# A Mamba, cross-attention and mixture-of-experts layer: first accumulation on ScalarE, small one-hot steps, mask on GpSimd, expert weights queued earlier, new order of steps

## The chip, the cores and the metric

One core of one Trainium2 chip. The metric is the device time of one execution in microseconds; for the kernel before, the median of three runs is 1736.03 us (1730.58 to 1737.15).

## The reference, cut to what matters

The input x has 32 sequences of 128 tokens of 256 values. Three sublayers follow each other, each on a layer norm and added to x:

```python
x_dbl = x_conv @ W_x                      # after x @ W_in, a causal convolution of 4 taps and SiLU
dt = sigmoid(dt_low @ W_dt + b_dt) * (DT_MAX - DT_MIN) + DT_MIN
def step(h, inp):                         # 512 channels x 16 states, over 128 tokens
    h = exp(dt_t[:, :, None] * A[None]) * h + (dt_t * x_t)[:, :, None] * B_t[:, None, :]
    return (h, jnp.sum(h * C_t[:, None, :], axis=-1))
y = (ys + x_conv * D_param) * silu(z_branch);  return y @ W_out
...
# cross attention, 8 heads, keys and values from ctx_2048, masked
...
top_id = argmax(x @ gate_w); score = sigmoid(max(x @ gate_w))
routed = swiglu of expert top_id on x * score (8 experts)
return shared_swiglu(x) + routed
```

## The kernel before, in words

**Two phases.** Phase A (`phase_a`, `run_groups`) does everything but the routed experts, in eight groups of four sequences (512 tokens). `route_and_run_experts` then reads the one-hot choices back, sorts the tokens by expert on the chip, and runs 39 tiles of 128 tokens through their expert's weights, which lie in the SBUF tensor `shared`.

**The units of phase A.** A group has 64 units: state n of 16 by channel chunk c of 4. Unit i is a chain over five engines. ScalarE writes dA = exp(dt * a) into one of two PSUM banks (L701). GpSimd multiplies u = dtx * B (L913) into a ring of four. VectorE scans h = dA * h + u (L812). TensorE transposes four pieces of h into one of two PSUM banks `hT` (L563). Seven units later (`ACC_LAG`), VectorE adds hT * C into `acc` (L825), or for the first state n = 0 writes it with one TENSOR_SCALAR (L822). Everything is fp32.

**The steps.** The rest of the layer (layer norms, convolution, attention, shared expert, router) is cut into named steps that are woven between the units. Five tables, PE_SLOT, ACT_SLOT, DVE_SLOT, POOL_SLOT and SP_SLOT, give each step a slot within a window of 64 units. They set only the order in each engine's instruction stream; semaphores set the time. SP_SLOT orders the DMA queue's stream, where every wait holds up all that stands behind it. Most steps of group g run in the window of group g + 1, so the last group has a tail with no units to weave.

Steps that matter here, with their lines: `y` transposes `acc` (TensorE L413) and VectorE adds x_conv * D to it (L732); `z` is the gate (tanh L580, VectorE L727); `yz` multiplies both on GpSimd (L857); `o`, `xo`, `dn` add a projection to the residual x1 (L748, L746); `cm` multiplies the context by the mask on GpSimd (L861); `mb` turns the mask into `mask_neg`, which `scores` adds on TensorE (L724); `lg` picks the expert on VectorE (L780 to L788); `xs` scales the tokens on GpSimd (L900). On the DMA queue `bb` broadcasts rows of B (L378), `xs`, `base` and `oh` store tokens, residual and one-hot (L385, L390, L382), and `xres` loads the next residual (L361).

**The expert weights.** Three loads of 4 MB each (L398) go into `shared`, where phase A keeps its rings and half of its double buffers. They stand in the DMA queue at slot UNITS + ACC_LAG:

```python
if slot == UNITS + ACC_LAG:
    sp.wait_ge(S["acc_done"], UNITS)
    wait_full(sp, "o", 1, GROUPS - 2)
    for dst, src in last_loads:
        sp.dma_start(dst, src).then_inc(S["last_loaded"], 16)
```

Of the kernel before, what the change touches and what calls it, by code (L numbers as in the profile page):

```python
# [25 lines left out]
P = 128  # L26
# [40 lines left out]
PE_SLOT = {("z0", 0): -21, ("z", 0): -21, ("z0", 1): -13, ("z", 1): -13, ("y", 0): 0, ("y", 1): 0, ("y", 2): 0,  # L67
# [13 lines left out]

ACT_SLOT = {("m1.0", 0): -16, ("m1.1", 0): -15, ("z", 0): -13, ("m1.2", 0): -10, ("m1", 0): -9, ("v1.0", 0): -7,
# [18 lines left out]

DVE_SLOT = {("z", 0): -13, ("z", 1): -5, ("y", 0): 6, ("y", 1): 6, ("y", 2): 7, ("z", 2): 8, ("y", 3): 9,
# [6 lines left out]

POOL_SLOT = {("nm1", 0): -6, ("ln1", 0): 7, ("yz", 0): 10, ("yz", 1): 10, ("yz", 2): 11, ("yz", 3): 12,  # L110
# [5 lines left out]

SP_SLOT = {("xin", 0): -91, ("bb", 0): -76, ("bb", 1): -74, ("bb", 2): -72, ("bb", 3): -65, ("bb", 4): -58,
# [3 lines left out]

SHIFT = {name: 1 for name in ("xin", "ln1", "n1", "t1", "xb", "xb0", "m1", "v1", "nm1", "cv", "th", "xc", "xd", "xd0", "ct", "B", "dt", "dx")}
SHIFT.update({name: 0 for name in ("src", "cm", "mb", "bb")})


def program(table):

    steps = {}
    for window in range(-1, GROUPS + 1):
        for (name, k), slot in table.items():  # L130
# [1148 lines left out]
```

## Time and profile before

| | |
|---|---|
| median of 3 runs | 1736.03 us (1730.58 to 1737.15) |
| the profiled execution | 1737.43 us, its span 1735.7 us |
| busy, share of the span | TensorE 78%, VectorE 71%, GpSimd 62%, ScalarE 53% |
| VectorE's scans (L812) | 512, from 71.7 to 1260.4 us |
| DMA | 91.42 MB, 52 GB/s over the span |
| chain that ended last | the 39 expert tiles on TensorE, back to 1479 us; the earlier stages are read apart |

The shares are averages over four stages: a start of 71 us, the units from there to some 1263 us, the tail of the last group to 1400 us with the weights' loads behind it to 1438 us, and the experts to the end. A busy time counts an instruction from start to end, and two neighbours on VectorE overlap by some 0.1 us, so what an instruction costs its engine is the distance between starts.

### The profile page before, as it was taken

What the parts mean: (1) busy time and instruction counts of PE and PEld (TensorE: products, weight loads), DVE (VectorE), ACT (ScalarE), POOL (GpSimd) and SP (SyncE); (2) the same over time, 40 slices, a digit from 0 to 9 for tenths busy, and PEclk for the clock granted to TensorE, in tenths of its full rate; (3) what the DMA queues carried; (4) which work ended last, traced back from release to release, by engine and by line L of the source; (5) the groups of instructions that cost most, each with busy time, mean ns of one, the idle gap of its engine ahead of it and who ended that gap; (6) DMA issues with size and microseconds to landing.
All of it is one profiled execution on the core that took longest, in us unless ns stands there. A gap on an engine that the chain in (4) does not pass through costs nothing. (4 is left out here: it accounts for less than half of the span.)

```text
span 1735.7 us, 23416 instructions
## 1 busy us (share of the span) xinstructions
PE 1347.7 (78%) x6718; PEld 898.6 (52%) x6718; DVE 1234.5 (71%) x1695; ACT 911.9 (53%) x2119; POOL 1077.2 (62%) x924
## 2 busy tenths in 40 slices
PE   2366796897889799888968987986795723999996
PEld 1143464565556456555645664664563413555554
DVE  0399999899999999999998999999951113222222
ACT  3566469538846973794597369537615200222221
POOL 2789888678787877878787778676620001343442
PEclk9667698998999799989989998998896765999998
DMA  4112110220202121011212010221110081122222
GB/s 145 43 37 80 43 31 32 68 61 31 69 19 73 38 65 59 31 55 39 67 43 63 31 55 19 69 65 34 44 37 1 0 277 47 32 42 43 43 43 30
DMA packets 66347, 91.42 MB, mean 53 GB/s; under 512 B 10256, under 2 KB 37904, under 8 KB 66224
## 3 DMA queue, kind: packets, MB, share of 16 engines
q1 hardware_dynamic: 58736, 79.70, 14.4%
q0 software_dynamic: 7488, 10.23, 3.7%
q8 instruction: 59, 0.97, 0.2%
q14 instruction: 64, 0.52, 0.1%
HBM read 75.75 MB, written 14.16 MB: 52 GB/s over the span
## 5 line engine op out<-in xcount | busy, mean ns | idle before, releaser
L913 POOL TENSOR_TENSOR shared<-shared 128x512 f32<-128x512 f32 x512 | 643.6, 1272 | 190.4 <-DVE shared L812 111.6
L812 DVE TENSOR_TENSOR_SCAN shared<-bank,shared 128x512 f32<-128x512 f32 x512 | 622.5, 1216 | 29.7 <-ACT bank L701 27.1
L701 ACT ACTIVATE bank<-shared,a_neg 128x508 f32<-128x508 f32 x512 | 353.2, 695 | 268.3 <-DVE shared L812 267.4
L563 PE MATMUL bank<-ident,shared 128*128 128x128 f32 x2048 | 347.2, 305 | 121.9 <-DVE acc L825 99.9
L563 PEld LDWEIGHTS bank<-ident,shared 128*128 128x128 f32 x2048 | 269.0, 157 | 269.5 <-DVE shared L812 154.4
L825 DVE SCALAR_TENSOR_TENSOR acc<-bank,c_tok,acc 128x512 f32<-128x512 f32 x480 | 351.3, 732 | 14.7 <-PE bank L563 14.4
L1117 POOL DMA_INDIRECT out<-e_y,slot x39 | 61.8, 1586 | 140.4 <-DVE e_y L1230 137.5
L1192 ACT ACTIVATE e_xT<-e_bank 128x256 f32<-128x256 f32 x39 | 15.0, 384 | 201.4 <-PE e_bank L1131 201.4
L887 POOL TENSOR_TENSOR shared<-shared 128x508 f32<-128x508 f32 (+2 forms) x96 | 109.4, 1139 | 14.6 <-ACT shared L674 10.1
L1220 DVE SCALAR_TENSOR_TENSOR e_act<-e_th,e_bank 128x512 f32<-128x512 f32 x39 | 26.8, 688 | 108.2 <-ACT e_th L1203 108.2
L622 ACT ACTIVATE sc<-bank,s_nmax 128x128 f32<-128x128 f32 x256 | 91.6, 379 | 17.0 <-DVE s_nmax L764 15.9
L631 ACT ACTIVATE sc<-sc,s_rec 128x128 f32<-128x128 f32 x256 | 87.0, 425 | 0.0
L413 PE MATMUL bank<-ident,sc 128*128 128x128 f32 x256 | 50.8, 339 | 46.4 <-ACT sc L631 42.7
L1148 PE MATMUL e_bank<-shared,e_xT 128*128 x156 | 77.5, 620 | 5.1 <-issue 4.2
L408 PE MATMUL bank<-xn1T,w_in 128*128 128x512 f32 x128 | 76.5, 707 | 4.3 <-ACT sc L622 4.3
L1165 PE MATMUL e_bank<-shared,e_actT 128*128 x312 | 73.8, 379 | 0.8 <-ACT e_actT L1209 0.8
L408 PE MATMUL bank<-shared,w_in 128*128 128x512 f32 x128 | 70.0, 661 | 5.0 <-ACT sc L622 4.3
L1155 PE MATMUL e_bank<-shared,e_xT 128*128 x156 | 73.4, 593 | 0.0
L1165 PEld LDWEIGHTS e_bank<-shared,e_actT 128*128 128x128 f32 x312 | 59.2, 190 | 25.2 <-issue 19.2
L413 PEld LDWEIGHTS bank<-ident,sc 128*128 128x128 f32 x256 | 36.5, 173 | 59.9 <-issue 55.8
L996 POOL DMA_INDIRECT e_x<-xs,slot x39 | 38.7, 992 | 46.0 <-DVE slot L1099 31.2
L408 PE MATMUL bank<-xnT,sh_gate 128*128 128x512 f32 x128 | 63.5, 623 | 2.8 <-ACT xnT L572 2.8
(176 smaller groups left out, 2288.7 us busy)
## 6 DMA issues: line engine op xcount, KB each, us to landing
shared<-b_rows SPq DMA_DIRECT2D x128, 256.0 KB, 3.2
ctx_at<-in_ctxT SPq DMA_DIRECT2D x8, 1024.0 KB, 7.0
shared<-in_x SPq DMA_DIRECT2D x8, 512.0 KB, 3.8
x<-in_x SPq DMA_DIRECT2D x8, 512.0 KB, 3.9
xs<-xn SPq DMA_DIRECT2D x8, 512.0 KB, 3.1
out<-x SPq DMA_DIRECT2D x8, 512.0 KB, 3.3
shared<-in_rt_gate SPq DMA_DIRECT2D x1, 4096.0 KB, 15.7
shared<-in_rt_up SPq DMA_DIRECT2D x1, 4096.0 KB, 26.1
```

What stands on the lines that cost most here:

```text
L408: return nc.tensor.matmul(out, lhsT, rhs, start=first, stop=last)
L413: ins = nc.tensor.transpose(out[:, b * P:(b + 1) * P], src(b), m.ident[:])
L563: ins = nc.tensor.transpose(m.hT[i % HT_BANKS][:, c * P:(c + 1) * P], m.h[:, n % H_RING, c, b * P:(b + 1) * P], m.ident[:])
L622: ins = nc.scalar.activation(m.sc[:, k % ATT_RING, b * P:(b + 1) * P], bank("s", k, g)[:, b * P:(b + 1) * P], ACT.Exp, bias=m.small["nmax" ...
L631: ins = nc.scalar.activation(sc, sc, ACT.Copy, scale=m.small["rec"][:, k * GB + b:k * GB + b + 1])
L701: nc.scalar.activation(m.dA[i % DA_RING].rearrange("p (b t) -> p b t", b=GB)[:, :, 1:P], m.dt[g % 2][:, c, :].rearrange("p (b t) -> p b t" ...
L812: nc.vector.tensor_tensor_scan(m.h[:, n % H_RING, c, :], m.dA[i % DA_RING], m.u[:, i % U_RING, :], 0.0, ALU.mult, ALU.add).then_inc(S["h_r ...
L825: stt(m.acc[:, b, :], m.hT[i % HT_BANKS][:], cn, m.acc[:, b, :], ALU.mult, ALU.add).then_inc(S["acc_done"], 1)
L887: tt(cv[:, :, j:P], cv[:, :, j:P], tap[:, :, 0:P - j], ALU.add).then_inc(S["conv_done"], 1)
L913: tt(m.u[:, i % U_RING, :], m.dtx[g % 2][:, c, :], m.bb[:, n % B_RING, :], ALU.mult).then_inc(S["u_ready"], 1)
L1148: ins = nc.tensor.matmul(g_bank[j % 2][:], xT[:, j % 2, k, :], w_gate[:, bass.ds(e * (KD * FF) + k * FF, FF)], start=(k == 0), stop=(k == ...
L1165: ins = nc.tensor.matmul(y_bank[:, 0:D], actT[:, j % 2, k, :], w_down[:, bass.ds(e * (KF * D) + k * D, D)], start=(k == 0), stop=(k == KF ...
```

## The change

It does five things.

1. For n = 0 the scaled copy hT -> acc leaves VectorE and becomes an ACTIVATE Copy with a scale on ScalarE, in ScalarE's stream at the same lag of 7 units. VectorE's first addition then waits for all four.
2. `lg` loses its three TENSOR_TENSOR instructions on 128 x 32. Four SCALAR_TENSOR_TENSOR of 128 x 8 read the logits from PSUM and do both the compare and the product; four TENSOR_SCALAR of 128 x 8 make the one-hot.
3. `mb` moves from VectorE to GpSimd, with a new semaphore that TensorE's `scores` wait for.
4. The expert weights' loads stand in the DMA queue ahead of the last group's three stores.
5. The five tables of slots are new. Of their changes the text speaks of `cm` on GpSimd (73 to 63), of `dx` (55, 63, 64, 66 to 58, 59, 64, 65), and of `mb` (VectorE 55 to GpSimd 69).

```diff
-POOL_SLOT = {("nm1", 0): -6, ("ln1", 0): 7, ("yz", 0): 10, ("yz", 1): 10, ("yz", 2): 11, ("yz", 3): 12,
+POOL_SLOT = {("nm1", 0): 2, ("yz", 0): 10, ("yz", 1): 11, ("yz", 2): 13, ("yz", 3): 14, ("ln1", 0): 14,
...
+            loads_at = UNITS + min(SP_SLOT[step] for step in (("xs", 0), ("base", 0), ("oh", 0)))
+            assert SP_SLOT["xres", 0] < loads_at - UNITS
             for slot in range(FIRST_SLOT, LAST_SLOT):
-                if slot == UNITS + ACC_LAG:
+                if slot == loads_at:
                     sp.wait_ge(S["acc_done"], UNITS)
...
                 if not second:
+                    pe.wait_ge(S["mask_neg"], g + 1)
                     for j in range(HC):
...
+                i = slot - ACC_LAG
+                if 0 <= i < UNITS and i % SLOTS < KI:
+                    g, b = i // SLOTS, i % KI
+                    act.wait_ge(S["hT_ready"], i + 1)
+                    wait_read(act, "ct", 0, g)
+                    wait_full(act, "y", KI - 1, g - 1)
+                    nc.scalar.activation(m.acc[:, b, :], m.hT[i % HT_BANKS][:], ACT.Copy, scale=m.c_tok[g % 2][:, b, 0:1]
+                                         ).then_inc(S["acc_done"], 1)
...
-                if name == "mb":
-                    dve.wait_ge(S["mask_in"], 16 * (g + 1))
-                    ts(m.mask_neg[:], m.mask_all[:], 0.0, MASKED, ALU.is_equal, ALU.mult)
...
-                    nc.vector.tensor_tensor(v3("eq"), lg, row("mx"), ALU.is_equal).then_inc(bank_free("lg", 0, g), 1)
+                    for b in range(GB):
+                        ins = stt(v3("eq")[:, b, :], lg[:, b, :], m.small["mx"][:, b:b + 1], m.first[:], ALU.is_equal, ALU.mult)
+                    ins.then_inc(bank_free("lg", 0, g), 1)
                     wait_read(dve, "lg", 0, g)
-                    nc.vector.tensor_tensor(v3("eq"), v3("eq"), first, ALU.mult).then_inc(S["route"], 1)
-                    dve.wait_ge(S["route"], 2 * g + 1)
                     nc.vector.tensor_reduce(m.small["m8"][:], v3("eq"), AX.X, ALU.max).then_inc(S["route"], 1)
-                    dve.wait_ge(S["route"], 2 * g + 2)
-                    nc.vector.tensor_tensor(v3("oh"), first, row("m8"), ALU.is_equal).then_inc(S["onehot"], 1)
+                    dve.wait_ge(S["route"], g + 1)
+                    for b in range(GB):
+                        ins = ts(v3("oh")[:, b, :], m.first[:], m.small["m8"][:, b:b + 1], None, ALU.is_equal)
+                    ins.then_inc(S["onehot"], 1)
...
-                if 0 <= i < UNITS:
+                if 0 <= i < UNITS and i % SLOTS >= KI:
...
+                    dve.wait_ge(S["acc_done"], i - b if n == 1 else i - KI + 1)
+                    stt(m.acc[:, b, :], m.hT[i % HT_BANKS][:], m.c_tok[g % 2][:, b, n:n + 1], m.acc[:, b, :], ALU.mult, ALU.add
+                        ).then_inc(S["acc_done"], 1)
...
+                elif name == "mb":
+                    pool.wait_ge(S["mask_in"], 16 * (g + 1))
+                    ts(m.mask_neg[:], m.mask_all[:], 0.0, MASKED, ALU.is_equal, ALU.mult).then_inc(S["mask_neg"], 1)
```

**VectorE at the boundary between two groups**, in the order of the program. L812 (L820 in the change) is the scan, L780 to L788 (L786 to L795) is the router, L732 (L740) the `y` step. Before:

```order
L780 TENSOR_REDUCE s_mx<-bank 128x4
L782 TENSOR_TENSOR s_eq<-bank,s_mx 128x32
L784 TENSOR_TENSOR s_eq<-s_eq,first 128x32
L786 TENSOR_REDUCE s_m<-s_eq 128x4
L788 TENSOR_TENSOR s_oh<-first,s_m 128x32
L746 SCALAR_TENSOR_TENSOR x<-bank,x 128x512
L732 SCALAR_TENSOR_TENSOR xc_1<-xc_1,d_quarter,bank 128x512 x2
L812 SCALAR_TENSOR_TENSOR shared<-bank,shared 128x512
L822 TENSOR_SCALAR acc<-bank,c_tok 128x512
L732 SCALAR_TENSOR_TENSOR xc_1<-xc_1,d_quarter,bank 128x512
```

Now:

```order
L786 TENSOR_REDUCE s_mx<-bank 128x4
L789 SCALAR_TENSOR_TENSOR s_eq<-bank,s_mx,first 128x8 x4
L792 TENSOR_REDUCE s_m<-s_eq 128x4
L795 TENSOR_SCALAR s_oh<-first,s_m 128x8 x4
L754 SCALAR_TENSOR_TENSOR x<-bank,x 128x512
L740 SCALAR_TENSOR_TENSOR xc_1<-xc_1,d_quarter,bank 128x512
L820 SCALAR_TENSOR_TENSOR shared<-bank,shared 128x512
L740 SCALAR_TENSOR_TENSOR xc_1<-xc_1,d_quarter,bank 128x512 x2
L820 SCALAR_TENSOR_TENSOR shared<-bank,shared 128x512
L740 SCALAR_TENSOR_TENSOR xc_1<-xc_1,d_quarter,bank 128x512
```

The four TENSOR_SCALAR into `acc` are gone, and so are the TENSOR_TENSOR of 128 x 32.

**ScalarE at the same boundary**, around the router's tanh `s_top`. L701 (L704) is dA, L580 (L583) the tanh of `z`, L656 (L659) and L646 are layer norm 1 of the next group. Before:

```order
L660 ACTIVATE s_top<-s_mx 128x4
L701 ACTIVATE bank<-shared,a_neg 128x4x127
L656 ACTIVATE shared<-shared,s_nb,s_rs 128x256
L701 ACTIVATE bank<-shared,a_neg 128x4x127
L580 ACTIVATE th_z<-bank 128x512
L701 ACTIVATE bank<-shared,a_neg 128x4x127
L580 ACTIVATE th_z<-bank 128x512
L656 ACTIVATE shared<-shared,s_nb,s_rs 128x256
L701 ACTIVATE bank<-shared,a_neg 128x4x127
L656 ACTIVATE shared<-shared,s_nb,s_rs 128x256
```

Now:

```order
L713 ACTIVATE acc<-bank,c_tok 128x512
L663 ACTIVATE s_top<-s_mx 128x4
L646 ACTIVATE shared,s_ssq<-shared,s_neg_mean 128x256
L704 ACTIVATE bank<-shared,a_neg 128x4x127
L713 ACTIVATE acc<-bank,c_tok 128x512
L583 ACTIVATE th_z<-bank 128x512
L704 ACTIVATE bank<-shared,a_neg 128x4x127
L713 ACTIVATE acc<-bank,c_tok 128x512
L704 ACTIVATE bank<-shared,a_neg 128x4x127
L713 ACTIVATE acc<-bank,c_tok 128x512
```

The four copies into `acc` (L713) stand between the dA of the next units; the norm steps stand later.

**The DMA queue at the end of phase A**, from the last `xres` load. Before:

```order
L361 DMA x<-in_x 128x4x256
L382 DMA onehot<-s_oh 128x32
L385 DMA xs<-xn 128x4x256
L390 DMA out<-x 128x4x256
L398 DMA shared<-in_rt_gate 128x16x512
L398 DMA shared<-in_rt_up 128x16x512
L398 DMA shared<-in_rt_down 128x32x256
```

Now:

```order
L361 DMA x<-in_x 128x4x256
L400 DMA shared<-in_rt_gate 128x16x512
L400 DMA shared<-in_rt_up 128x16x512
L400 DMA shared<-in_rt_down 128x32x256
L382 DMA onehot<-s_oh 128x32
L385 DMA xs<-xn 128x4x256
L390 DMA out<-x 128x4x256
```

The three loads of weights stand ahead of the last group's three stores, not between them.

## Rows read from the trace of the kernel before

**Rows 1.** Busy time by stretch: us of each engine, instructions, granted TensorE clock, DMA.

```profile
core 0: us, PE busy (x) PEld busy (x) DVE busy (x) ACT busy (x) POOL busy (x), PEclk, DMA share, GB/s
71.00:1263.00 1192.00, 970.42 (x5243) 661.56 (x5244) 1108.85 (x1447) 781.75 (x1800) 933.77 (x790) 0.89 0.15 49
650.00:700.00 50.00, 47.31 (x218) 33.15 (x217) 47.40 (x65) 17.27 (x30) 35.44 (x32) 0.97 0.19 59
700.00:750.00 50.00, 38.21 (x275) 27.06 (x277) 46.08 (x58) 44.27 (x107) 44.18 (x37) 0.92 0.09 27
1263.00:1400.00 137.00, 104.33 (x507) 71.06 (x505) 38.54 (x80) 40.08 (x132) 14.92 (x17) 0.80 0.05 16
1400.00:1438.00 38.00, 0.00 (x0) 0.00 (x0) 0.00 (x0) 0.00 (x0) 0.00 (x0) 0.52 1.02 345
```


**Rows 2.** Groups of VectorE in 71 to 1263: busy us, mean ns, idle before.

```profile
L812 DVE TENSOR_TENSOR_SCAN shared<-bank,shared 128x512 f32<-128x512 f32 x512 | 622.5, 1216 | 29.7 <-ACT bank L701 27.1 <-POOL shared L913 1.0 <-issue 1.0
L825 DVE SCALAR_TENSOR_TENSOR acc<-bank,c_tok,acc 128x512 f32<-128x512 f32 x473 | 346.0, 732 | 13.3 <-PE bank L563 13.3
...
L822 DVE TENSOR_SCALAR acc<-bank,c_tok 128x512 f32<-128x512 f32 x32 | 23.3, 727 | 0.1
...
L784 DVE TENSOR_TENSOR s_eq<-s_eq,first 128x32 f32<-128x32 f32 x6 | 19.2, 3202 | 0.2
...
L788 DVE TENSOR_TENSOR s_oh<-first,s_m 128x32 f32<-128x32 f32 x6 | 5.8, 964 | 0.2
...
L724 DVE TENSOR_SCALAR mask_neg<-mask_all 128x512 f32<-128x512 f32 x8 | 4.1, 512 | 0.0
```


**Rows 3.** Waits of VectorE in 71 to 1263: us, times, longest us.

```profile
DVE shared L812 <- ACT bank L701: 27.1, 27, 5.0
DVE x L748 <- PE bank L408: 14.5, 14, 1.5
DVE acc L825 <- PE bank L563: 13.3, 29, 1.8
DVE s_rec L771 <- ACT sc L622: 12.6, 11, 2.0
DVE x L748 <- DMA x<-in_x: 11.5, 6, 2.4
```


**Rows 4.** Timeline of VectorE at a boundary between groups: start us, us, instruction.

```profile
664.33 0.18 DVE L780 TENSOR_REDUCE s_mx<-bank 128x4 f32<-128x32 f32 x1
...
664.77 3.20 DVE L784 TENSOR_TENSOR s_eq<-s_eq,first 128x32 f32<-128x32 f32 x1
...
669.11 0.68 DVE L746 SCALAR_TENSOR_TENSOR x<-bank,x 128x512 f32<-128x512 f32 x1
...
671.03 1.21 DVE L812 TENSOR_TENSOR_SCAN shared<-bank,shared 128x512 f32<-128x512 f32 x1
672.16 0.72 DVE L822 TENSOR_SCALAR acc<-bank,c_tok 128x512 f32<-128x512 f32 x1
672.80 0.73 DVE L732 SCALAR_TENSOR_TENSOR xc<-xc,d_quarter,bank 128x512 f32<-128x512 f32 x1
...
697.18 0.36 DVE L719 BATCH_NORM_AGGREGATE s_mv<-s_st 128x2 f32<-128x6 f32 x4
```


**Rows 5.** Timeline of GpSimd at the same boundary.

```profile
663.39 4.53 POOL L861 TENSOR_TENSOR ctx_at<-ctx_at,mask_all 128x2048 f32<-128x2048 f32 x1
667.88 1.26 POOL L913 TENSOR_TENSOR shared<-shared 128x512 f32<-128x512 f32 x1
```


**Rows 6.** The mask line L724: duration ns min/median/max.

```profile
L724 DVE TENSOR_SCALAR mask_neg<-mask_all x8: 417/417/1181, 173.1 to 1242.2; 128x512 f32<-128x512 f32 x8
```


**Rows 7.** Groups of ScalarE over the span: scaled copies out of PSUM.

```profile
L674 ACT ACTIVATE shared<-bank,conv_w 128x512 f32<-128x512 f32 x96 | 64.6, 714 | 0.9 <-POOL shared L887 0.9
```


**Rows 8.** Groups of GpSimd over the span.

```profile
L913 POOL TENSOR_TENSOR shared<-shared 128x512 f32<-128x512 f32 x512 | 643.6, 1272 | 190.4 <-DVE shared L812 111.6 <-DMA shared<-b_rows 76.4 <-POOL shared L904 0.2
...
L904 POOL TENSOR_TENSOR shared<-shared 128x512 f32<-128x512 f32 x16 | 20.4, 1276 | 9.4 <-ACT shared L693 9.4
...
L843 POOL TENSOR_TENSOR s_rs<-s_rs,minus_half 128x4 f32<-128x4 f32 x16 | 16.6, 1036 | 1.3
```


**Rows 9.** Timeline of the DMA queue's issues at the end of phase A.

```profile
1292.25 0.37 SPq L361 DMA_DIRECT2D x<-in_x  x1
...
1399.11 0.38 SPq L390 DMA_DIRECT2D out<-x  x1
1399.58 0.45 SPq L398 DMA_DIRECT2D shared<-in_rt_gate  x1
...
1406.47 10.52 SPq L398 DMA_DIRECT2D shared<-in_rt_down  x1
...
1438.61 0.37 SPq L1003 DMA_DIRECT2D oh_all<-onehot  x1
```


**Rows 10.** DMA issues by line: KB each, median us to landing.

```profile
out<-x SPq DMA_DIRECT2D x8, 512.0 KB, 3.3
...
shared<-in_rt_down SPq DMA_DIRECT2D x1, 4096.0 KB, 31.6
```

More of the change, by code:

```diff
@@ L65 @@
 HT_LAG = 5
-PE_SLOT = {("z0", 0): -21, ("z", 0): -21, ("z0", 1): -13, ("z", 1): -13, ("y", 0): 0, ("y", 1): 0, ("y", 2): 0,
[13 rows of a table removed]
-ACT_SLOT = {("m1.0", 0): -16, ("m1.1", 0): -15, ("z", 0): -13, ("m1.2", 0): -10, ("m1", 0): -9, ("v1.0", 0): -7,
[18 rows of a table removed]
-DVE_SLOT = {("z", 0): -13, ("z", 1): -5, ("y", 0): 6, ("y", 1): 6, ("y", 2): 7, ("z", 2): 8, ("y", 3): 9,
[6 rows of a table removed]
-POOL_SLOT = {("nm1", 0): -6, ("ln1", 0): 7, ("yz", 0): 10, ("yz", 1): 10, ("yz", 2): 11, ("yz", 3): 12,
[5 rows of a table removed]
-SP_SLOT = {("xin", 0): -91, ("bb", 0): -76, ("bb", 1): -74, ("bb", 2): -72, ("bb", 3): -65, ("bb", 4): -58,
[3 rows of a table removed]
+PE_SLOT = {("z0", 0): -25, ("z", 0): -24, ("z0", 1): -13, ("z", 1): -12, ("y", 0): 0, ("y", 1): 0, ("y", 2): 0,
[13 rows of a table added]
+ACT_SLOT = {("z", 0): -15, ("m1.0", 0): -10, ("z", 1): -3, ("m1.1", 0): -1, ("m1.2", 0): 1, ("m1", 0): 1,
[18 rows of a table added]
+DVE_SLOT = {("z", 0): -15, ("z", 1): -3, ("y", 0): 6, ("y", 1): 7, ("y", 2): 7, ("y", 3): 8, ("z", 2): 9,
[6 rows of a table added]
+POOL_SLOT = {("nm1", 0): 2, ("yz", 0): 10, ("yz", 1): 11, ("yz", 2): 13, ("yz", 3): 14, ("ln1", 0): 14,
[5 rows of a table added]
+SP_SLOT = {("xin", 0): -84, ("bb", 0): -76, ("bb", 1): -71, ("bb", 2): -70, ("bb", 3): -63, ("bb", 4): -62,
[3 rows of a table added]
 SHIFT = {name: 1 for name in ("xin", "ln1", "n1", "t1", "xb", "xb0", "m1", "v1", "nm1", "cv", "th", "xc", "xd", "xd0", "ct", "B", "dt", "dx")}
@@ L721, in step @@
             def step(name, k, g):
-                if name == "mb":
-                    dve.wait_ge(S["mask_in"], 16 * (g + 1))
-                    ts(m.mask_neg[:], m.mask_all[:], 0.0, MASKED, ALU.is_equal, ALU.mult)
-                elif name == "z":
+                if name == "z":
                     dve.wait_ge(S["z_tanh"], KI * g + k + 1)
@@ L777, in step @@
                     v3 = lambda t: m.small[t][:].rearrange("p (b e) -> p b e", e=E)
-                    row = lambda t: m.small[t][:].unsqueeze(2).broadcast_to([P, GB, E])
-                    first = m.first[:].unsqueeze(1).broadcast_to([P, GB, E])
                     nc.vector.tensor_reduce(m.small["mx"][:], lg, AX.X, ALU.max).then_inc(S["top_logit"], 1)
                     dve.wait_ge(S["top_logit"], g + 1)
-                    nc.vector.tensor_tensor(v3("eq"), lg, row("mx"), ALU.is_equal).then_inc(bank_free("lg", 0, g), 1)
+                    for b in range(GB):
+                        ins = stt(v3("eq")[:, b, :], lg[:, b, :], m.small["mx"][:, b:b + 1], m.first[:], ALU.is_equal, ALU.mult)
+                    ins.then_inc(bank_free("lg", 0, g), 1)
                     wait_read(dve, "lg", 0, g)
-                    nc.vector.tensor_tensor(v3("eq"), v3("eq"), first, ALU.mult).then_inc(S["route"], 1)
-                    dve.wait_ge(S["route"], 2 * g + 1)
                     nc.vector.tensor_reduce(m.small["m8"][:], v3("eq"), AX.X, ALU.max).then_inc(S["route"], 1)
-                    dve.wait_ge(S["route"], 2 * g + 2)
-                    nc.vector.tensor_tensor(v3("oh"), first, row("m8"), ALU.is_equal).then_inc(S["onehot"], 1)
+                    dve.wait_ge(S["route"], g + 1)
+                    for b in range(GB):
+                        ins = ts(v3("oh")[:, b, :], m.first[:], m.small["m8"][:, b:b + 1], None, ALU.is_equal)
+                    ins.then_inc(S["onehot"], 1)
                 elif name == "g":
@@ L814, in _ @@
                 i = slot - ACC_LAG
-                if 0 <= i < UNITS:
+                if 0 <= i < UNITS and i % SLOTS >= KI:
                     g, n, b = i // SLOTS, i % SLOTS // KI, i % KI
                     dve.wait_ge(S["hT_ready"], i + 1)
-                    cn = m.c_tok[g % 2][:, b, n:n + 1]
-                    if n == 0:
-                        wait_read(dve, "ct", 0, g)
-                        wait_full(dve, "y", KI - 1, g - 1)
-                        ts(m.acc[:, b, :], m.hT[i % HT_BANKS][:], cn, None, ALU.mult).then_inc(S["acc_done"], 1)
-                    else:
-                        dve.wait_ge(S["acc_done"], i - KI + 1)
-                        stt(m.acc[:, b, :], m.hT[i % HT_BANKS][:], cn, m.acc[:, b, :], ALU.mult, ALU.add
-                            ).then_inc(S["acc_done"], 1)
+                    dve.wait_ge(S["acc_done"], i - b if n == 1 else i - KI + 1)
+                    stt(m.acc[:, b, :], m.hT[i % HT_BANKS][:], m.c_tok[g % 2][:, b, n:n + 1], m.acc[:, b, :], ALU.mult, ALU.add
+                        ).then_inc(S["acc_done"], 1)
                 for name, k, g in dve_steps.get(slot, ()):
@@ L915, in _ @@
                     step(name, k, g)
-A_SEMS = ("neg_mean", "ssq1", "sum1", "bias_added", "normed", "rec_ready", "acc_done", "b_stored", "bank_free0", "bank_free1", "bank_free2", "bank_free3", "bank_full", "base_stored",
+A_SEMS = ("mask_neg", "neg_mean", "ssq1", "sum1", "bias_added", "normed", "rec_ready", "acc_done", "b_stored", "bank_free0", "bank_free1", "bank_free2", "bank_free3", "bank_full", "base_stored",
           "bb0", "bb1", "bb2", "bn2", "bn3", "cm_done", "conv_done", "ctx_in", "cv_tanh", "dA_ready",
```

90 rows, old and new, of tables (ACT_SLOT, DVE_SLOT, PE_SLOT, POOL_SLOT) are left out of this document.

## The prediction

> **What bounds the kernel now.** I read the busy time by stretch first [rows 1]. In the units, 71 to 1263 us, VectorE is busy for 1108.9 of 1192 us, TensorE for 970.4, GpSimd for 933.8 and ScalarE for 781.8: VectorE bounds this stage, and what leaves it is worth time there. The other engines have room on the mean, but not everywhere: ScalarE is at 44.3 of 50 us from 700 to 750 (the softmax), though at 17.3 around the boundary between groups, 650 to 700. From 1263 to 1400 us, the tail of the last group, VectorE works for 38.5 of 137 us, and a saving on it is worth next to nothing. From 1400 to 1438 us no engine works at all while DMA moves 345 GB/s: the expert weights, with nothing beside them.
>
> Next the groups of VectorE [rows 2]. Scans and additions are nearly all of its time. Three lines that the change touches stand out: L822, 32 times 727 ns; L784, 3202 ns for 32 elements a partition; L788, 964 ns for as many. The waits [rows 3] come to 79.0 us in their five largest lines, most of it for ScalarE and TensorE, each wait at most 5.0 us long. The timeline of a boundary [rows 4] gives what an instruction costs: the scan starts at 671.03 and the next at 672.16, so 1.13 us, and L822 0.64 us (to 672.80), less than its duration. It also shows the router at its worst: from 664.33 to 669.11, 4.78 us, VectorE picks experts. GpSimd's timeline [rows 5] says why. Its product `cm` runs from 663.39 to 667.92, and L784, which starts at 664.77, ends at 667.97, with it. VectorE's short instruction waits inside its own duration.
>
> **The change, part by part.** I sum against the profiled execution, 1737.43 us; the median of 1736.03 is 1.4 us lower.
>
> *First accumulation.* 32 instructions of L822 leave VectorE at 0.64 us each: 20.5 us, all in the bounding stage. ScalarE gets 32 scaled copies from PSUM. It has none of this form in these rows; the nearest is the scaled copy L674, 714 ns [rows 7], so 32 x 0.71 = 22.8 us more on an engine with 410 us of idle in the stage. The copies stand between the dA of units 8 to 11, and dA runs at most two units ahead of the scan. Behind each copy therefore wait dA, then the scan. Per unit ScalarE then has dA, the copy and a tanh of `z`: at some 0.6 to 0.7 each 2 us at most, against 1.13 us of scan and 0.6 of a `y` or `z` step on VectorE. The lead of two units pays for that with little left over.
>
> *One-hot.* The new form is a reduce, four small instructions, a reduce, four small ones. A reduce of this size takes 0.18, four independent instructions of 128 x 2 took 0.36 us together (L719 [rows 4]). That makes 0.2 + 0.4 + 0.2 + 0.4 = 1.2, with the gaps 1.3 us. The gain is 4.8 - 1.3 = 3.5 us for each of the six groups whose L784 lies in the stage [rows 2]: 21.0 us. The lower bound for the gain takes 0.18 for each small one, 1.9 us in all: 17 us. The other two groups decide in the tail, where VectorE has time: nothing. That the new steps do not wait for GpSimd is part of this. The first four read the logits in PSUM. The last four read SBUF with one tensor, as L724 does, whose seven instances of eight took 417 ns for 512 elements and one 1181 [rows 6]: it waited 0.76 us once. And `cm`, the long one, now stands seven units before the router instead of beside it.
>
> The Trainium skill ("SBUF — State Buffer", section "Who interferes with whom") states that VectorE with two SBUF inputs contends with a GpSimd instruction that reads SBUF, that a tensor_scalar can take the shared ports in its fast mode too, and that whoever comes first holds them to its end. The trace agrees for L784, which ended with `cm`. By that rule the four new TENSOR_SCALAR may each be held; that is a rival below.
>
> *Mask.* Eight instructions of L724, 4.1 us less 0.08 of overlap each: 3.5 us off VectorE. GpSimd takes them; its full-size product is 1.27 us [rows 8], a copy-like form on one input is not shown, so 0.2 to 1.3 us each, at most 10 us in a stage where it idles for 258. TensorE's `scores` gain a wait for it, but the mask is made in slot 69 and read 18 units later, some 30 us: nothing.
>
> *Weights.* The loads now follow the `xres` load of the last group, issued at 1292.25 [rows 9]. The last load landed 38.5 us after the first was issued (1399.58; 1406.47 + 31.6 [rows 10] = 1438.1). So they are in by about 1335 us, under the tail, which has 60 us left by then. Behind them on the queue stand only the stores of the last group's tokens, choices and residual, which come at the end of the tail (the residual's at 1399.11); the queue is held for some 17 us of issue. They land in the SBUF of the unit rings, which nothing uses once the last accumulation is done. Phase A then ends with the residual's store: issued 1399.11, 0.4 to issue, 3.3 to land [rows 10], and the 0.5 us that lay between the last landing and the next phase: 1403.3 in place of 1438.6 [rows 9]. That is 35.3 us. If the store is slower the end moves by that alone; a load that took twice its time would still be hidden.
>
> *New order.* This has no row of its own. Two places are worse than before, and I bound them. First, GpSimd has within slots 58 to 65 eight products of a unit, the four `dx` (1.28 each [rows 8]), norm factors and `cm` (4.53): 8 x 1.27 + 4 x 1.27 + 4.5 + some 1.7 for the norm factors (one takes 1.04 [rows 8], three are small) = 21.4 us, against some 16 us in which VectorE does its eight units, and a lead of three to four units, 5 us. That leaves some 0.5 to 1 us that the scan waits. Before, `cm` stood where VectorE was held by it anyway. Second, at the boundary layer norm 1 now follows the fourth `yz` on GpSimd, and ScalarE's norm steps wait for it in front of a dA: again 0 to 1 us. I put both at 1.2 us a group, 8 us for seven. On the other side, the old waits [rows 3] may fall; there is no row that says so, and I take them as they are. The start before 71 us I leave alone too.
>
> **Sum:** 35.3 + 20.5 + 21.0 + 3.5 - 8 = 72.3; 1737.4 - 72.3 = 1665 us, 4.1% under the median. The stages: units end near 1226, phase A near 1366, the experts take what they took.
>
> **Rivals.**
>
> *The order takes back more.* ScalarE, full in the softmax [rows 1], or TensorE, at 970 us in a stage that shrinks to 1155, makes VectorE wait as it gets faster: a saved 45 us becomes 10. For it: VectorE already waits 27.1 us for dA and 13.3 for transposes [rows 3]. Against: most of the savings lie at the boundary, where ScalarE idles [rows 1]. 1737.4 - 35.3 - 10 = 1692 us. Chance 0.17.
>
> *The order gives.* No loss of 8 us, and 20 of the 79 us of waits go: 1737.4 - 35.3 - 45 - 20 = 1637 us. For it: the waits repeat in each group at the same places, so one moved step removes six or seven. Against: some of them are chains, as the store and load of the residual (11.5 us). Chance 0.13.
>
> *The small steps are held.* Each of the four TENSOR_SCALAR of the one-hot falls behind a product of GpSimd: 4 x 1.27 x 6 = 30 us at the most, and 1695 us; with every second one held, 1680. That is the rule on the shared ports above at its full price. For it: the one mask of 1181 ns [rows 6], L788's 964. Against: the four follow each other at once, and after a unit's product GpSimd has to wait for `y`. Chance 0.06.
>
> *Slower.* ScalarE's copy waits for the last `y` of the previous group and for hT, and holds dA behind it; the scan, then h, then hT wait in a ring. For no gain at all the boundaries must lose 80 us more than the sum has, 10 us for each of eight groups, 2.5 us per copy; for slower by 0.5%, 1745 us, some 11 us a group. The last `y` is four short transposes behind the `dn` step, and the copies come one a unit, so I see 1 us, not 10. Chance 0.02. That the weights' loads do not move is excluded by the order of the queue; that they run no earlier would need a late `xres`, which is itself needed by the last group.
>
> **How the numbers follow.** The forecast has 0.60, with 1650 to 1680 us as its own range; the four rivals above have 0.17, 0.13, 0.06 and 0.02; the last 0.02 is for no difference. The range 1643 to 1695 us takes in the forecast, the held steps, half of the second rival and more than half of the first. A measurement of this kernel can tell 0.5%, about 9 us, from no change: faster 0.95, within it 0.03, slower 0.02.
>
> **What would show it.** No idle stretch of 38 us before the experts, and weights' loads issued near 1256 us, right behind `xres`; the one-hot's part of VectorE below 1.5 us, with no instruction of 3 us; 480 additions and no TENSOR_SCALAR into `acc` on VectorE; the units' stage shorter by 37 us; VectorE's waits for dA up by less than 1.5 us a group. Wrong would be: waits of VectorE above 100 us in the stage, small steps of 0.5 us or more, or a tail longer than 137 us.

## The result and the profile after

The changed kernel takes 1622.82 us (median of four, 1621.81 to 1623.91), the kernel before 1735.84 beside it: ratio 0.9354, 95% interval 0.9334 to 0.9375. It gains 113 us where the prediction had 71, and lies outside its range. The profiled execution took 1621.81 us, 115.6 less than that of before.

Busy time by stretch of the changed kernel, from the first scan to the end of the last, and from there to the experts:

```profile
core 0: us, PE busy (x) PEld busy (x) DVE busy (x) ACT busy (x) POOL busy (x), PEclk, DMA share, GB/s
72.80:1182.10 1109.30, 934.06 (x5229) 635.98 (x5230) 1063.09 (x1435) 794.77 (x1839) 946.57 (x800) 0.93 0.16 52
1182.10:1323.80 141.70, 107.12 (x521) 72.67 (x519) 41.22 (x92) 40.57 (x133) 16.20 (x18) 0.81 0.31 108
```

Read the same way, the units of the kernel before last from 71.7 to 1261.6 us:

```profile
71.70:1261.60 1189.90, 969.02 (x5237) 660.69 (x5238) 1107.55 (x1446) 780.45 (x1797) 933.08 (x790) 0.89 0.15 49
```

That is 1189.9 us, VectorE busy for 1107.6 and idle for 82.3. After it is 1109.3, 1063.1 and 46.2. So the stage is 80.6 us shorter: 44.5 of work and 36.1 of waits. The start is 1.1 us longer, the way from the last scan to the experts 35.3 us shorter (177.0 to 141.7), the experts 0.8 (297.1 to 296.3): together 115.6.

The groups of VectorE in 71 to 1183 us and one router of the changed kernel on VectorE's timeline, against [rows 2] and [rows 4]:

```profile
L820 DVE TENSOR_TENSOR_SCAN shared<-bank,shared 128x512 f32<-128x512 f32 x512 | 621.1, 1213 | 19.2 <-ACT bank L704 15.2 <-POOL shared L918 1.7 <-issue 1.5
L795 DVE TENSOR_SCALAR s_oh<-first,s_m 128x8 f32<-128x8 f32 x24 | 3.8, 227 | 0.2
L789 DVE SCALAR_TENSOR_TENSOR s_eq<-bank,s_mx,first 128x8 f32<-128x8 f32 x24 | 3.8, 220 | 0.2
```

```profile
629.70 0.18 DVE L786 TENSOR_REDUCE s_mx<-bank 128x4 f32<-128x32 f32 x1
629.92 0.63 DVE L789 SCALAR_TENSOR_TENSOR s_eq<-bank,s_mx,first 128x8 f32<-128x8 f32 x4
630.58 0.19 DVE L792 TENSOR_REDUCE s_m<-s_eq 128x4 f32<-128x32 f32 x1
630.80 0.63 DVE L795 TENSOR_SCALAR s_oh<-first,s_m 128x8 f32<-128x8 f32 x4
631.34 0.68 DVE L754 SCALAR_TENSOR_TENSOR x<-bank,x 128x512 f32<-128x512 f32 x1
```

The router takes 1.64 us (629.70 to 631.34) where it took 4.78. No instruction of it is held.

VectorE's waits in the units, the counterpart of [rows 3]:

```profile
DVE shared L820 <- ACT bank L704: 15.2, 31, 4.4
DVE acc L827 <- PE bank L566: 8.6, 18, 1.9
DVE x L756 <- PE bank L410: 5.9, 6, 1.0
DVE x L756 <- DMA x<-in_x: 5.6, 6, 1.2
DVE s_nmax L772 <- PE bank L410: 3.9, 7, 0.6
DVE shared L820 <- POOL shared L918: 1.7, 3, 1.2
...
DVE s_rec L779 <- ACT sc L625: 1.3, 5, 0.3
```

The five lines of before, 79.0 us, are 36.6 now. The wait for s_rec has all but gone. That for GpSimd's product, where the prediction feared up to 1 us a group, is 1.7 us in all.

The DMA queue at the end of phase A, against [rows 9]:

```profile
1213.59 0.37 SPq L361 DMA_DIRECT2D x<-in_x  x1
1214.06 0.79 SPq L400 DMA_DIRECT2D shared<-in_rt_gate  x1
...
1320.32 0.38 SPq L390 DMA_DIRECT2D out<-x  x1
1323.84 0.36 SPq L1008 DMA_DIRECT2D oh_all<-onehot  x1
```

The weights are issued 0.5 us behind `xres`, and from the last store to the experts' first load only 3.5 us pass.

### The profile page after: what moved, and what is told of

The parts are those of the page before. It is cut to its first block and busy times, and to the rows that moved or that the text cites. A ratio compares the mean times of both kernels' runs of the same rounds, so it can differ in the third digit from the quotient of the medians.

```text
span 1620.1 us, 23456 instructions
## 1 busy us (share of the span) xinstructions
PE 1315.6 (81%) x6718; PEld 874.9 (54%) x6718; DVE 1191.5 (74%) x1695; ACT 923.6 (57%) x2151; POOL 1090.8 (67%) x932
## 5 line engine op out<-in xcount | busy, mean ns | idle before, releaser
L820 DVE TENSOR_TENSOR_SCAN shared<-bank,shared 128x512 f32<-128x512 f32 x512 | 621.1, 1213 | 19.2 <-ACT bank L704 15.2
L704 ACT ACTIVATE bank<-shared,a_neg 128x508 f32<-128x508 f32 x512 | 359.7, 706 | 157.3 <-DVE shared L820 157.0
L566 PE MATMUL bank<-ident,shared 128*128 128x128 f32 x2048 | 326.9, 293 | 101.9 <-DVE acc L827 88.2
L566 PEld LDWEIGHTS bank<-ident,shared 128*128 128x128 f32 x2048 | 257.0, 151 | 238.7 <-DVE shared L820 135.3
L415 PE MATMUL bank<-ident,sc 128*128 128x128 f32 x256 | 46.1, 310 | 60.4 <-ACT sc L634 57.1
L843 POOL TENSOR_SCALAR s_rs<-s_mv 128x4 f32<-128x4 f32 x16 | 3.7, 233 | 121.1 <-DVE s_mv L730 121.1
L410 PE MATMUL bank<-shared,w_in 128*128 128x512 f32 x128 | 76.1, 712 | 8.8 <-ACT sc L625 8.0
L415 PEld LDWEIGHTS bank<-ident,sc 128*128 128x128 f32 x256 | 32.2, 157 | 70.8 <-issue 66.1
```

The lines of the kernel that those rows point to most:

```text
L410: return nc.tensor.matmul(out, lhsT, rhs, start=first, stop=last)
L566: ins = nc.tensor.transpose(m.hT[i % HT_BANKS][:, c * P:(c + 1) * P], m.h[:, n % H_RING, c, b * P:(b + 1) * P], m.ident[:])
L704: nc.scalar.activation(m.dA[i % DA_RING].rearrange("p (b t) -> p b t", b=GB)[:, :, 1:P], m.dt[g % 2][:, c, :].rearrange("p (b t) -> p b t" ...
L820: nc.vector.tensor_tensor_scan(m.h[:, n % H_RING, c, :], m.dA[i % DA_RING], m.u[:, i % U_RING, :], 0.0, ALU.mult, ALU.add).then_inc(S["h_r ...
```

## The experiments

Ratios are to the kernel before on the same chip; brackets are 95% intervals. The experiments ran on several chips, on which the medians of the kernel before lie between 1734.07 and 1736.87 us, so a difference between two medians is good to some 3 us at best. "Busy" and "idle" are VectorE's, from the first scan to the end of the last. Where an experiment keeps the old form of a step, only that step's code is the old one.

**1. The weights alone**, in the kernel before:

```diff
-                if slot == UNITS + ACC_LAG:
+                if slot == loads_at:
```

> The kernel before with the expert weights' loads queued ahead of the last group's stores, nothing else. Both theories: the 35 us between the last residual store and the experts' phase go, 1736 - 35 = 1701 us (1698 to 1704), VectorE's units untouched (last scan near 1260 us). If early loads disturbed the tail, it would be above 1706.

1695.85 us, ratio 0.9774 [0.9742, 0.9806]. In the trace the last store is issued at 1400.81 and the experts' load at 1404.37, against 1438.61 [rows 9]: 34.2 us. The medians differ by 39.8, the profiled executions by 33.8; the median lies 2 us below the expected range, and the 35 us lie within the interval (34 to 45 us). The term holds.

**2. The tables alone**, all five new, with the old code (`mb` on VectorE at slot 55, weights late):

> The kernel before with the five new tables of slots alone (mask still on VectorE). Theory 'the order removed the waits': VectorE's waits in the units fall from 83 to about 46 us, and L784 loses its 3.2 us stalls because the context product no longer stands beside it (some 15 us): 1736 - 36 - 15 = 1685 us (1675 to 1695). Rival 'the waits fell because VectorE had less to do': the waits stay near 80 us and the time is 1715 to 1725.

1681.15 us, 0.9691 [0.9660, 0.9722]. The order alone gives 55 us, where the prediction had it cost 8. Its units:

```profile
71.80:1210.30 1138.50, 945.04 (x5227) 643.42 (x5228) 1089.57 (x1445) 779.31 (x1807) 932.35 (x792) 0.91 0.17 51
```

Busy falls from 1107.6 to 1089.6 us: with `cm` elsewhere, the old product L784 takes 417 ns on the mean of all eight, where it took 2449. Idle falls from 82.3 to 48.9.

**3. The code alone**: first accumulation, one-hot, mask and weights in the old order (`mb` added to GpSimd's slot 69).

> The kernel after with the five old tables (mask on GpSimd in slot 69). Theory 'order': weights 35, first accumulation 20, mask 3, one-hot 9 to 21 (the context product again runs beside the small steps and may hold them), waits as before: 1657 to 1670 us. Rival 'less work on VectorE removes waits by itself': 1620 to 1635 us, waits of VectorE below 55 us.

1695.33 us, 0.9773 [0.9742, 0.9804], the same as the weights alone. Three edits for which the prediction had 45 us give nothing in the old order, and both expectations are missed. Its units:

```profile
72.00:1260.80 1188.80, 969.21 (x5237) 662.16 (x5238) 1085.71 (x1436) 797.10 (x1829) 947.98 (x798) 0.89 0.16 49
```

Busy falls by 21.9 us and idle grows by 20.8. Two places show why. First the one-hot's group in the units:

```profile
L795 DVE TENSOR_SCALAR s_oh<-first,s_m 128x8 f32<-128x8 f32 x24 | 24.1, 1066 | 0.2
```

Beside `cm` the small steps are held as L784 was: 24.1 us for 24, against 3.8 for 24 after. Of the four at 662 us, the first lasts 2519 ns, to the end of `cm`, the second to the end of GpSimd's next product, and the other two are short. Second the boundary, where TensorE, ScalarE and VectorE show:

```profile
669.64 3.62 PE L410 MATMUL bank<-sh_down,kv_act 128*128 128x256 f32 x16
```

```profile
674.59 0.69 ACT L713 ACTIVATE acc<-bank,c_tok 128x512 f32<-128x512 f32 x1 [2.38 <-PE bank L566]
675.45 0.60 ACT L583 ACTIVATE th_z<-bank 128x512 f32<-128x512 f32 x1 [0.17 <-PE bank L410]
```

```profile
676.08 0.69 DVE L735 SCALAR_TENSOR_TENSOR th_z<-th_z,bank 128x512 f32<-128x512 f32 x1 [0.83 <-ACT th_z L583]
677.15 1.22 DVE L820 TENSOR_TENSOR_SCAN shared<-bank,shared 128x512 f32<-128x512 f32 x1 [0.38 <-ACT bank L704]
```

TensorE is at the second half of `dn`; ScalarE's fourth copy waits 2.38 us for hT; the tanh of `z` behind it is late, and VectorE waits for that. VectorE's waits for th_z rise from 1.1 us to 15.0:

```profile
DVE th_z L735 <- ACT th_z L583: 15.0, 13, 1.7
```

**4. The first accumulation back on VectorE**, in the changed kernel:

```diff
-                    nc.scalar.activation(m.acc[:, b, :], m.hT[i % HT_BANKS][:], ACT.Copy, scale=m.c_tok[g % 2][:, b, 0:1]
-                                         ).then_inc(S["acc_done"], 1)
...
+                        ts(m.acc[:, b, :], m.hT[i % HT_BANKS][:], cn, None, ALU.mult).then_inc(S["acc_done"], 1)
```

> The kernel after with the first accumulation back on VectorE. 32 x 0.64 = 20.5 us more work on the bounding engine: 1623 + 20 = 1643 us (1639 to 1648). If the copies on ScalarE held back dA in exchange, it would be less than 15 us slower.

1647.43 us, 0.9513 [0.9478, 0.9548]: 24.6 us more. Busy rises by 20.6 us, the prediction's 20.5 (32 x 0.64), idle by 4.9.

**5. The old one-hot back**, in the changed kernel:

```diff
-                    for b in range(GB):
-                        ins = ts(v3("oh")[:, b, :], m.first[:], m.small["m8"][:, b:b + 1], None, ALU.is_equal)
-                    ins.then_inc(S["onehot"], 1)
+                    nc.vector.tensor_tensor(v3("oh"), first, row("m8"), ALU.is_equal).then_inc(S["onehot"], 1)
```

> The kernel after with the old one-hot (three TENSOR_TENSOR of 128 x 32). My forecast's price, 21 us for the small steps, gives 1644 us. New theory 'the place of the context product did it, not the small steps': with that product away from the router, L784 took 417 ns on the mean in the tables-alone kernel, so nothing is lost: 1617 to 1626 us.

1625.38 us, 0.9339 [0.9305, 0.9373]: no difference beyond the noise. The small steps themselves are worth nothing once `cm` is away.

**6. The mask back on VectorE** (slot 55), in the changed kernel:

> The kernel after with the mask back on VectorE (its slot 55). Forecast's price 3.5 us: 1626. In the tables-alone kernel the mask line took 1208 ns on the mean, held behind GpSimd: 8 x 1.1 = 9 us: 1632 us. GpSimd in turn is free of 8 x 1.95 us, which gives at most 2 us back. So 1624 to 1634.

1628.74 us, 0.9368 [0.9342, 0.9394]. The median is 5.9 us higher, the ratio 2.4 us, and the intervals overlap: a loss is not clear of the noise. The units of the profiled execution are 7.0 us longer. Its line takes more than the 512 ns of [rows 2] (first row); GpSimd's takes more than the bound of 1.3 us (second, changed kernel):

```profile
L735 DVE TENSOR_SCALAR mask_neg<-mask_all 128x512 f32<-128x512 f32 x8 | 9.9, 1236 | 0.9 <-DMA mask_all<-in_mask 0.9
```

```profile
L867 POOL TENSOR_SCALAR mask_neg<-mask_all 128x512 f32<-128x512 f32 x8 | 15.6, 1948 | 0.7
```

**7 and 8. `cm` alone moved**, in the kernel before and in the kernel of experiment 3:

```diff
-             ("cm", 0): 73,
+             ("cm", 0): 63,
```

> The kernel before with one step moved: the context product on GpSimd from slot 73 to 63. Theory 'place of the product': L784 falls from 2450 to about 400 ns, 6 x 3 = 18 us less VectorE work; if the stage keeps it, 1736 - 18 = 1718 us. Theory 'in the old order saved work turns into waits', as the code-alone kernel shows: VectorE's busy time falls by 18 us, the time by less than 5.

> The code of the change in the old order (1695 us) with the context product in slot 63. The small steps of the one-hot, 899 ns each there, fall to 220 ns: 20 us less VectorE work. Theory 'place': 1675 us. Theory 'old order turns savings into waits': 1690 to 1697 us.

1716.54 us, 0.9876 [0.9829, 0.9924], and 1680.04, 0.9662 [0.9636, 0.9688]. Busy falls by 20.7 and 18.3 us, with one slot changed; the times fall by 20 and 15. In the first, L784 is:

```profile
L784 DVE TENSOR_TENSOR s_eq<-s_eq,first 128x32 f32<-128x32 f32 x8 | 3.3, 416 | 0.3
```

**9. `cm` alone moved back**, in the changed kernel:

> The changed kernel, with only cm put back from slot 63 to 73, beside the router. Theory (place of cm decides what the short VectorE steps cost): the small one-hot steps are held again (mean of the four some 600 to 900 ns in place of 269, the other small additions of the router about 1 us), and the time rises by 13 to 20 us, to about 1636 to 1643. Rival (in the new order VectorE has slack at that place, since its waits for TensorE and ScalarE fill what the hold takes): the time stays within 4 us of 1623.

1652.03 us, 0.9532 [0.9510, 0.9553]: 29 us more, above what I expected. Its one-hot group and its units:

```profile
L795 DVE TENSOR_SCALAR s_oh<-first,s_m 128x8 f32<-128x8 f32 x24 | 24.0, 1065 | 0.2
```

```profile
71.50:1209.30 1137.80, 951.60 (x5227) 653.43 (x5228) 1083.11 (x1435) 796.09 (x1839) 947.26 (x800) 0.90 0.16 51
```

Busy is up by 20.0, idle by 8.5: acc's waits go from 8.6 to 19.6 us. Part of that may be spread between executions, as experiment 5, with the same order and as fast as the changed kernel, has 15.7 us on that line.

This leaves 57 us, 1680.04 to 1622.82, for the rest of the order (53 by the ratios). With the old code the same rest is worth 35 us, 1716.54 (experiment 7) to 1681.15 (experiment 2): the other 22 are work that the code edits save and the old order turns into waits. VectorE's waits in the kernel with all code changes and `cm` at 63:

```profile
DVE shared L820 <- ACT bank L704: 28.9, 29, 5.0
DVE x L756 <- PE bank L410: 16.8, 14, 1.5
DVE acc L827 <- PE bank L566: 14.9, 32, 2.2
DVE s_rec L779 <- ACT sc L625: 12.6, 11, 2.0
DVE x L756 <- DMA x<-in_x: 12.3, 6, 3.1
DVE th_z L735 <- ACT th_z L583: 11.6, 13, 1.5
```

97.1 us; the changed kernel has 36.9 on the same six lines (th_z: 0.3). Three steps on these waits were moved one at a time.

**10. The reciprocals later**, in the kernel before:

```diff
-            ("s", 1): 29, ("r", 0): 30, ("s", 2): 30, ("r", 1): 31, ("s", 3): 32, ("r", 2): 32, ("r", 3): 34,
+            ("s", 1): 29, ("s", 2): 30, ("r", 0): 31, ("s", 3): 32, ("r", 1): 33, ("r", 2): 35, ("r", 3): 37,
```

> The kernel before, with only VectorE's eight reciprocals r given later slots (31, 33, 35, 37, 44, 45, 48, 49), as in the changed kernel. Theory (the gain of the new order in VectorE's waits is a sum of steps that were called before their input was there): VectorE's wait for ScalarE's s_rec falls from 12.6 us to under 3 and is not made up elsewhere; the time falls by about 10 to 12 us, to some 1724 us. Rival (waits only move to the next instruction): s_rec falls as well but the waits for dA and x rise by as much, and the time stays within 3 us of the kernel before.

1810.94 us, 1.0438 [1.0414, 1.0463]: 76 us slower, where one expectation had it faster and the other within 3 us. VectorE's wait for s_rec is gone, and these stand in its place, VectorE's and ScalarE's in the units:

```profile
DVE shared L806 <- ACT bank L695: 86.0, 75, 5.0
DVE acc L819 <- PE bank L557: 32.3, 38, 2.7
```

```profile
ACT sc L625 <- DVE s_rec L765: 53.6, 22, 2.9
```

ScalarE's normalizing `nm`, which kept its slot, now waits for the reciprocal with the dA of the next units behind it.

**11. The two `xo` later**, in the kernel before:

```diff
-            ("xo", 0): 54, ("mb", 0): 55, ("xo", 1): 55, ("ln3", 0): 55, ("ct", 0): 58,
+            ("mb", 0): 55, ("xo", 0): 55, ("xo", 1): 57, ("ln3", 0): 57, ("ct", 0): 58,
```

> The kernel before, with only VectorE's xo and ln3 given later slots (xo 55 and 57, ln3 57), as in the changed kernel. Theory: the wait of x for TensorE's products falls from 14.5 us to about 6 and the time falls by some 8 us, to about 1728. Rival: the two xo share a path with ln3, g and u behind them, so that the wait turns up as a later one (acc, u, or th_z), and the time stays within 3 us of the kernel before or grows by a few.

1755.98 us, 1.0122 [1.0092, 1.0152]: 21 us slower, more than either expectation allowed. The wait for x from TensorE leaves the list of the units, but acc's rises from 13.3 to 30.3 and the scan's for dA from 27.1 to 34.0.

**12. The second `dn` behind hT**, in the kernel of `cm` at 63 with all code changes:

```diff
-            ("dn0", 1): 66, ("dn", 1): 66}
+            ("dn0", 1): 68, ("dn", 1): 69}
```

> The kernel of c_cm63 (three code changes in the old order, cm at 63), with only TensorE's second half of dn moved behind hT and z3 (slots 68 and 69 in place of 66). Theory (TensorE's 3.6 us of dn stand ahead of hT and z3, and the late tanh eats the first accumulation's gain): VectorE's waits for th_z fall from 11.6 us to under 3, and the time from 1680 to about 1671. Rival (the boundary is bound by another chain, and th_z is only the last name on it): th_z's waits go, acc's or dA's rise by as much, and the time stays within 3 us of 1680.

1685.29 us, 0.9709 [0.9674, 0.9744]. The interval overlaps that of the kernel it starts from. th_z falls only from 11.6 to 8.2 us, and a new wait of 15.6 us for TensorE stands at L754, the `dn` step itself. Experiment 3 saw the `dn` in the way; moving it alone only changes who is late.

**13 to 16. One block of steps moved on all engines**, from the kernel of `cm` at 63. The attention's edit, in part, brought together from the tables of ScalarE, VectorE and TensorE:

```diff
-("nm.0", 0): 32, ("nm", 0): 33,   ("r", 0): 30, ("r", 1): 31,   ("a", 0): 26, ("a", 1): 28,
+("nm.0", 0): 33, ("nm", 0): 34,   ("r", 0): 31, ("r", 1): 33,   ("a", 0): 27, ("a", 1): 29,
```

> The kernel of c_cm63 (three code changes in the old order, cm at 63), with all attention steps (q, s, r, nm, a, av) on all engines at their slots in the changed kernel. Theory (the reciprocals' waits go when ScalarE's normalizing nm, which reads them, is moved as well): VectorE's s_rec waits fall from 12.6 us to under 3, no dA waits of 80 us appear as they did when r alone was late, and the time falls from 1680 us by 8 to 15, to about 1668. Rival (only the whole order fits together): the waits of dA or acc grow, and the time is 1680 or more.

> The kernel of c_cm63, with only the steps that prepare the next group's scan (xb, cv, th, xc, xd, dt, dx, ct, bx, B and the DMA loads bb of the scan) at their slots in the changed kernel, on all engines. Theory (blocks add up, and this one feeds ScalarE's dA copies, VectorE's longest wait): the dA waits fall from 28.9 us towards 15, and the time by 5 to 15 us, to about 1670. Rival (only the whole order fits): 1680 or more.

> The kernel of c_cm63, with only the steps around the group's boundary (z, y, yz, o, k, v, t1, t2, norms 1 and 2) at their slots in the changed kernel, on all engines. Theory (blocks add up): VectorE's waits for th_z (11.6 us), for x from TensorE and from DMA (16.8 and 12.3 us) fall by 15 us or more in sum, and the time by 10 to 20 us, to about 1665. Rival (only the whole order fits): 1680 or more.

> The kernel of c_cm63, with only the steps of the feed-forward and router (xo, norm 3, t3, g, u, lg, dn, mask, xs) at their slots in the changed kernel, on all engines; cm stays at 63. Theory (blocks add up): the x waits for TensorE fall from 16.8 us to about 6 and th_z's go, with TensorE's second dn behind hT, and the time falls by 8 to 15 us, to about 1668. Rival (only the whole order fits, as with xo moved alone, which cost 20 us): 1680 or more.

All four went the rival's way:

| new order for | us | ratio |
|---|---|---|
| attention | 1759.72 | 1.0149 [1.0114, 1.0183] |
| preparation of the scan | 1738.94 | 1.0035 [1.0007, 1.0062] |
| boundary | 1716.97 | 0.9904 [0.9874, 0.9933] |
| feed-forward and router | 1691.07 | 0.9766 [0.9738, 0.9795] |

The second is the median of ten executions, 1730.35 to 1753.00. Against 1680.04 they lose 80, 59, 37 and 11 us, 187 in sum (85, 65, 42 and 18 by the ratios); all four together gain 57, with five steps of the DMA queue (`xin`, `xres`, `src`, `base`, `oh`) that are in no block. With attention alone, the wait for s_rec is gone, as theory said, and VectorE's waits in the units begin with:

```profile
DVE acc L825 <- PE bank L564: 85.2, 67, 6.7
DVE shared L818 <- ACT bank L702: 41.4, 40, 5.0
```

With the feed-forward block alone the longest is one that the changed kernel has for 1.7 us only:

```profile
DVE shared L818 <- POOL shared L916: 25.5, 7, 5.0
```

**17 and 18. Two blocks, and three**: attention with the scan's preparation; then the changed kernel with only the feed-forward block old. The five steps of the DMA queue are at their old slots in the first and at their new ones in the second.

> The kernel of c_cm63, with both the attention steps and the steps that prepare the next group's scan at their slots in the changed kernel, on all engines. Theory (these two share ScalarE's slots 27 to 54 and were placed for each other, so that each alone cost 80 and 59 us and both together cost nothing or gain): at most 1680 us, VectorE's acc waits under 25 us where attention alone had 85, and s_rec's under 3. Rival (each block needs the group's boundary too): 1700 us or more.

> The changed kernel, with only the feed-forward and router steps (xo, norm 3, t3, g, u, lg, dn, mask, xs) back at their slots in the kernel before, on all engines; cm stays at 63. Theory (the blocks fit together, and this one least: alone it cost 11 us, so it is loosely bound to the others): 1630 to 1650 us, with VectorE's x waits for TensorE back from 5.9 us to about 15. Rival (the order works as a whole only): 1680 us or more.

1706.80 us, 0.9823 [0.9779, 0.9866], and 1661.86, 0.9562 [0.9520, 0.9605]. The first goes the rival's way; the two blocks together cost 27 us where each alone cost 80 and 59, so they do fit each other, but not the rest. In the second the x waits are back at 22.6 us; it costs 39 us, more than expected and less than the rival's price. The same block costs 11 us when moved alone into the old order and gives 39 when it completes the new one.

## Why the prediction was wrong

**Weights:** 35.3 predicted, 35.3 in the stage, and the working holds: from the last store's issue to the experts' first load it takes 3.5 us for 39.5, in a tail that is 0.7 us longer. The loads follow `xres` as forecast, at 1214 us and not near 1256, as the units ended earlier.

**First accumulation:** 20.5 predicted; 20.6 of VectorE's work (experiment 4). The size is right, but the text took it for paid with the lead of two units "with little left over", and spoke of the copy's wait for hT only in its last rival. The room is there only with the new order: together with the other code edits it is worth nothing in the old one, where hT comes late. There the mechanism of the first rival, saved work that turns into waits, is what happens (experiment 3).

**One-hot:** 18 to 21 of the 21.0 us came (experiments 7 to 9), but by another edit. The prediction knew that L784 was held by `cm` and wrote the gain down to the small steps, with the moved `cm` as an aside. Experiments 3, 5, 7 and 9 turn it round: `cm` moved gives it with the old form too, the small steps without the move give nothing. The held steps of the third rival exist at the old slot, 24.0 us for 24 steps (experiment 9): 227 ns for the step away from `cm`, 1065 on the mean beside it. The Trainium skill ("SBUF — State Buffer", section "Who interferes with whom") states that a tensor_scalar of VectorE can take the port pair that it shares with GpSimd, and that whoever comes first holds the pair to its end. The runs agree: the first of four small steps ends with `cm` (experiment 3).

**Mask:** 3.5 predicted; experiment 6 has 2.4 to 5.9, not clear of the noise. GpSimd's price was outside its bound (1.95 us for at most 1.3), and no cost of it shows: VectorE waits 1.7 us for GpSimd's product with the mask there and without.

**New order, the step that failed:** "I put both at 1.2 us a group, 8 us for seven", as a loss. The stage shows the sum of the work to 0.5 us (45.0 predicted, 44.5 measured), and the waits at -36.1 us instead of +8: 44 us, the whole miss. The two feared places cost next to nothing: 1.7 us for GpSimd's product, and the waits for dA fell by 12. The working named two new waits, kept the 79 us of old ones because "there is no row that says so", and so put their going at nothing in the sum. The rival in which they go had the right sign; it let 20 us go, and 36 went: with 36 its own sum gives 1621 us. Its reason, that "one moved step removes six or seven" waits, is not what the runs show, as steps moved singly removed a wait and brought longer ones (experiments 10 and 11).

The parts add up: 34 us for the weights (experiment 1), 55 for the order with `cm` in it (experiment 2) and 25 for the first accumulation in the new order (experiment 4) make 114, and 113 are measured.

**What made the waits go** is settled in part. It is the order (experiment 2), and beyond `cm` it is no single step tried and none of four blocks: each block moved alone makes the kernel slower (13 to 16), as do two of the single steps (10 and 11), and the gain comes as the blocks are completed (1707, 1662, 1623 us with two, three, four). A wait such as s_rec's was no loss that a later slot wins back. That it marks where a chain over engines stands against the scan is my reading, not shown. Which steps together carry the 57 us stays open. So does the part of the five steps of the DMA queue, which change between experiments 17 and 18 along with the third block and were not tried alone.

A second thing moved with the waits and was not held fixed: TensorE's granted clock. In the units it is 0.89 before, 0.93 after, and 0.85 in experiments 10, 13 and 14, where TensorE is busy for 1010, 1020 and 1005 us with the matmuls that take it 969 before. Experiment 13's units, and a stretch of the softmax in the kernel before:

```profile
72.60:1325.10 1252.50, 1020.16 (x5237) 690.45 (x5238) 1069.74 (x1436) 800.62 (x1829) 947.27 (x798) 0.85 0.15 46
```

```profile
592.28:610.87 18.59, 14.17 (x82) 8.96 (x81) 17.54 (x25) 18.48 (x60) 15.02 (x12) 0.63 0.13 44
```

The 0.63 is mostly the lower of its two levels, 1.2 and 2.4 GHz; in the 18.6 us ahead of it TensorE had been busy for 12.9. In the kernel before VectorE is idle as much where the clock is full as where it is not (0.70 and 0.67 us of each 10), but in experiment 13 it is 1.00 and 1.84. That speaks against the clock as the source of the old waits, and leaves it a share in what the single blocks cost; whether the low clock or the wait came first no run shows.

## What to carry to other kernels

Where several engines follow fixed orders, read the sum of the bounding engine's waits as the most that a new order can win back from them, and put that end in the range too. It does not bound what an order may take: moving the attention's steps alone raised the idle time from 101.7 to 182.8 us. Don't judge an order by moving one step: the same block cost 11 us in one order and gave 39 in another. And when a short instruction is long in the trace, look at what its neighbour engine does at that moment: moving the neighbour's one step gave what rewriting the instruction was to give.

## What the hardware showed beside

GpSimd's TENSOR_SCALAR with two operations on 128 x 512 takes 1948 ns, a TENSOR_TENSOR of the same size 1276. VectorE's TENSOR_SCALAR of 128 x 8 on `s_oh` takes 227 ns on the mean, and 1065 beside GpSimd's product of 128 x 2048. VectorE's mask line, 512 ns on the mean at its place in the old order [rows 2], takes 1236 in the new one (experiment 6).
